# The second norm's rows move from VectorE to ScalarE, and the gate products ahead of the next transposes

### Which function is being tuned?

```python
x = x + gnn(layernorm(x))     # 1250 rows of 768, 20000 edges, 12 heads of 64
h2 = layernorm(x)             # the second norm
scores = softmax(h2 @ gate_w.T)          # 32 experts, the best two of each row
x = x + sum of the two experts' outputs, weighted   # 3 layers and a last one, gelu between
```

### Which lines change?

VectorE no longer writes the normalised rows. It makes the reciprocal of the root and its product with the negative mean (`scales`), and ScalarE writes the rows from the two (`norm2`, an Identity with a scale and a bias for each row). VectorE runs one tile ahead with `x1_sum`. TensorE does the gate products of tile t-1 ahead of the transposes of tile t. ScalarE's loop has a new order: squares of t+1, copies of t-1, rows of t, scores of t-1. The reciprocals of the first tile come as an instruction of their own, and ScalarE runs one root on a constant ahead of the loop, which loads the table.

```diff
@@ GpSimd
             pool.wait_ge(rden_ready, 1)
-            for t in range(NT):
+            scale(0)
+            pool.wait_ge(rden_ready, 2)
+            for t in range(1, NT):
                 scale(t)
@@ VectorE
-            v.reciprocal(rden[:, :, :], rden[:, :, :]).then_inc(rden_ready, 1)
+            v.reciprocal(rden[:, 0, :], rden[:, 0, :]).then_inc(rden_ready, 1)
+            v.reciprocal(rden[:, 1:NT, :], rden[:, 1:NT, :]).then_inc(rden_ready, 1)
...
-                    dve.wait_ge(h2_ready, t - 1)
+                    dve.wait_ge(nmr_ready, t - 1)
+                    dve.wait_ge(sq_ready, t - 1)
...
-            def norm2(t):
-                dve.wait_ge(h2_ready, t)
+            def scales(t):
                 dve.wait_ge(sd2_ready, t + 1)
-                link(v.reciprocal(rstd[:, :], sd2[:, t % 2:t % 2 + 1]))
                 if t >= 2:
 
-                    dve.wait_ge(h2_turned, t - 1)
-                    dve.wait_ge(h2_out[t % 2], t // 2 * 16)
-                v.tensor_scalar(xg[t % 2].rearrange("p (c q) -> p q c", c=C6),
-                                base[:, t].rearrange("p (q c) -> p q c", c=C6),
-                                nmean[:, t % 2:t % 2 + 1], rstd[:, 0:1], ALU.add, ALU.mult).then_inc(h2_ready, 1)
+                    dve.wait_ge(h2_ready, t - 1)
+                link(v.reciprocal(rs2[:, t % 2:t % 2 + 1], sd2[:, t % 2:t % 2 + 1]))
+                v.tensor_tensor(nmr[:, t % 2:t % 2 + 1], nmean[:, t % 2:t % 2 + 1], rs2[:, t % 2:t % 2 + 1], ALU.mult)\
+                    .then_inc(nmr_ready, 1)
...
+            x1_sum(0)
             for t in range(NT):
-                x1_sum(t)
-                if t:
-                    norm2(t - 1)
-                if t >= 3:
-                    largest(t - 3)
+                if t + 1 < NT:
+                    x1_sum(t + 1)
+                scales(t)
+                if t >= 2:
+                    largest(t - 2)
+                if t in (4, 7):
+                    choices((t - 4) // 3)
                 if t in (5, 8):
-                    choices(t // 3 - 1)
-                if t in (6, 9):
-                    positions(t // 3 - 2)
+                    positions((t - 5) // 3)
             z9 = NT - 1
-            norm2(z9)
-            largest(NT - 3)
             largest(NT - 2)
@@ ScalarE
+            def norm2(t):
+                act.wait_ge(nmr_ready, t + 1)
+                if t >= 2:
+
+                    act.wait_ge(h2_turned, t - 1)
+                    act.wait_ge(h2_out[t % 2], t // 2 * 16)
+                a.activation(xg[t % 2].rearrange("p (c q) -> p q c", c=C6),
+                             base[:, t].rearrange("p (q c) -> p q c", c=C6), ACT.Identity,
+                             bias=nmr[:, t % 2:t % 2 + 1], scale=rs2[:, t % 2:t % 2 + 1]).then_inc(h2_ready, 1)
...
+            a.activation(sd[:, :], eps[:, :], ACT.Sqrt)
             deviation2(0)
...
             for t in range(NT):
                 if t + 1 < NT:
                     deviation2(t + 1)
-                else:
-                    logits(t - 1)
-                act.wait_ge(h2_turned, t + 1)
-                for i in range(2 if t < NT - 1 else 1):
-                    a.activation(xgT[t % 2][:, 3 * i:3 * i + 3, :],
-                                 duo[:, i, 0:3 * P].rearrange("p (c n) -> p c n", c=3), ACT.Copy)\
-                        .then_inc(h2T_ready, 1)
-                if 1 <= t < NT - 1:
+                if t:
+                    copies(t - 1)
+                norm2(t)
+                if t:
                     logits(t - 1)
+            copies(NT - 1)
             logits(NT - 1)
@@ TensorE
-            for t in range(NT - 1):
+            for t in range(NT):
                 if t + 2 < NT:
                     residual(t + 2)
                 if t in (5, 8):
                     ranks(t // 3 - 1)
-                turn2(t)
                 if t:
                     gates(t - 1)
-            gates(NT - 2)
-            turn2(NT - 1)
+                turn2(t)
```

More of the change, by code:

```diff
@@ L223, in gnn_moe_kernel @@
         sd2 = sb("sd2", [P, 2])
+        rs2 = sb("rs2", [P, 2])
+        nmr = sb("nmr", [P, 2])
         iota_p = sb("iota_p", [P, P], F16)
@@ L301, in gnn_moe_kernel @@
          w_ready, mult_done, edge_done, agg_added, wide_iota, wide_step, attention_done, small_turned,
-         smallT_ready, rden_ready, res_done, scaled, summed, x1_ready, mean2_ready, sq_ready, sd2_ready, h2_ready,
+         smallT_ready, rden_ready, res_done, scaled, summed, x1_ready, mean2_ready, sq_ready, sd2_ready, nmr_ready, h2_ready,
          h2_turned, h2T_ready, logits_done, logits_read, maxed, maxed_index, ex_in,
@@ L315, in gnn_moe_kernel @@
              "w_ready mult_done edge_done agg_added wide_iota wide_step attention_done small_turned "
-             "smallT_ready rden_ready res_done scaled summed x1_ready mean2_ready sq_ready sd2_ready h2_ready "
+             "smallT_ready rden_ready res_done scaled summed x1_ready mean2_ready sq_ready sd2_ready nmr_ready h2_ready "
              "h2_turned h2T_ready logits_done logits_read maxed maxed_index ex_in "
@@ L1310, in deviation2, with copies @@
                              scale=1.0 / F).then_inc(sd2_ready, 1)
+            def norm2(t):
[6 more added lines that the diff above has]
+                             bias=nmr[:, t % 2:t % 2 + 1], scale=rs2[:, t % 2:t % 2 + 1]).then_inc(h2_ready, 1)
+            def copies(t):
+                act.wait_ge(h2_turned, t + 1)
+                for i in range(2 if t < NT - 1 else 1):
+                    a.activation(xgT[t % 2][:, 3 * i:3 * i + 3, :],
+                                 duo[:, i, 0:3 * P].rearrange("p (c n) -> p c n", c=3), ACT.Copy)\
+                        .then_inc(h2T_ready, 1)
+            a.activation(sd[:, :], eps[:, :], ACT.Sqrt)
             deviation2(0)
```

### Where does the old version spend its time?

The page is one execution under the profiler, slowest core; times in us unless marked ns, Lnnn a source line. Parts: engine busy times, 40 slices in busy tenths (PEclk is TensorE's granted clock), DMA queues, the critical chain, the costliest instruction groups (busy, mean ns, idle before and its releaser), DMA issues.

```text
span 648.2 us, 9932 instructions
## 1 busy us (share of the span) xinstructions
PE 576.1 (89%) x3131; PEld 428.3 (66%) x3131; DVE 380.2 (59%) x819; ACT 227.1 (35%) x589; POOL 283.3 (44%) x371
## 2 busy tenths in 40 slices
PE   0883899999999999977984999999999999999892
PEld 0772455555555555557974888888888888888450
DVE  3787689789889899979965222222222222221287
ACT  1563334934334334215522333333333333333100
POOL 2304777777777777239345133333333333321100
PEclk9995799999999999987865999999999999999855
DMA  8864999998988998431265499999999999992395
GB/s 255 300 263 147 313 314 312 360 369 311 312 308 280 320 309 310 134 126 78 99 228 169 154 317 336 335 316 332 312 334 323 329 329 328 318 334 90 121 413 209
DMA packets 58872, 175.77 MB, mean 271 GB/s; under 512 B 10271, under 2 KB 27063, under 8 KB 58323
## 3 DMA queue, kind: packets, MB, share of 16 engines
q1 hardware_dynamic: 38995, 95.90, 42.2%
q0 software_dynamic: 17680, 79.05, 34.4%
q10 hardware_dynamic: 2160, 0.37, 0.3%
HBM read 160.64 MB, written 24.45 MB: 286 GB/s over the span
## 4 chain that ended last, share of the span: by engine, by line
PE 71%; DVE 13%; issue 6%; POOL 4%; DMA 3%; ACTq 1%; ACT 1%; DVEq 0%; POOLq 0%
PE bank L1488 26%; PE bank L1673 14%; PE bank L1640 13%; PE bank L1647 9%; PE duo L1415 4%; POOL ring L530 4%; DMA ring<-edge_rows,si 2%; DVE xs L1179 2%; PE bank L1590 2%; PE bank L1621 2%; DVE bns L651 2%; DVE ring L948 1%; DVE aggw L927 1%; DVE xs L1067 1%; DVE aggw L671 1%
## 5 line engine op out<-in xcount | busy, mean ns | idle before, releaser
L1488 PE MATMUL bank<-ring,ohr 128*128 128x390 f32 x628 | 211.1, 498 | 4.8 <-DVE ring L794 4.8
L530 POOL DMA_INDIRECT ring<-edge_rows,si x157 | 157.5, 1003 | 80.4 <-PE bank L1488 32.8
L1488 PEld LDWEIGHTS bank<-ring,ohr 128*128 128x128 f32 x628 | 119.8, 192 | 91.5 <-issue 8.9
L794 DVE TENSOR_TENSOR ring<-ring,duo 128x780 f32<-128x780 f32 x157 | 147.0, 957 | 1.2 <-ACT duo L1255 1.2
L593 POOL DMA_INDIRECT y<-ring,so x32 | 32.6, 1019 | 157.4 <-DVE ring L1088 149.8
L1081 DVE TENSOR_SCALAR ring<-bank,bT 128x128 f32<-128x128 f32 x64 | 22.2, 350 | 109.5 <-PE bank L1647 107.0
L1415 PE MATMUL duo<-ident,ring 128*128 128x128 f32 x312 | 47.9, 295 | 18.8 <-DVE ring L948 8.5
L1088 DVE TENSOR_SCALAR ring<-bank,slot_v 128x384 f32<-128x384 f32 x32 | 19.8, 618 | 74.9 <-PE bank L1673 74.9
L1415 PEld LDWEIGHTS duo<-ident,ring 128*128 128x128 f32 x312 | 39.0, 153 | 21.9 <-DVE ring L948 10.2
L1244 ACT ACTIVATE ohr<-iota_p,ndm 128x128 f32<-128x128 f16 x157 | 49.6, 387 | 6.6 <-DVE flags L759 6.6
L1640 PE MATMUL bank<-ring,aggw 128*128 128x128 f32 x384 | 46.3, 278 | 0.0
(11 more groups left out here) (220 smaller groups left out, 771.3 us busy)
## 6 DMA issues: line engine op xcount, KB each, us to landing
aggw<-in_L_ffn_W SPq DMA_DIRECT2D x16, 768.0 KB, 4.7
aggw<-in_L_ffn_Wl SPq DMA_DIRECT2D x16, 768.0 KB, 10.1
aggw<-in_L_ffn_W SPq DMA_DIRECT2D x32, 256.0 KB, 6.5
ring<-y SPq DMA_DIRECT2D x9, 768.0 KB, 9.3
ring<-in_L_ffn_W SPq DMA_DIRECT2D x8, 768.0 KB, 4.8
ring<-in_L_ffn_Wl SPq DMA_DIRECT2D x8, 768.0 KB, 10.0
hres<-in_L_ffn_W SPq DMA_DIRECT2D x8, 768.0 KB, 4.8
hres<-in_L_ffn_Wl SPq DMA_DIRECT2D x8, 768.0 KB, 10.1
```

The costliest lines, as they stand in the source:

```text
L530: g.indirect_dma_start(ring[:, j % SLOTS * FX:(j % SLOTS + 1) * FX], None, h_dram, bass.IndirectOffsetOnAxis(si[:, j:j + 1], 0), bounds_ch ...
L794: v.tensor_tensor(G[:, k, :, 1:DX], G[:, k, :, 1:DX], w.unsqueeze(2).broadcast_to([P, H, D1]), ALU.mult).then_inc(mult_done, 1)
L1488: ins = T.matmul(pair(g, i), ohr[:, j % SLOTS, :], G[:, j % SLOTS, i * HH:(i + 1) * HH, 1:DX], start=(j == GROUPS[g]), stop=(j == GROUPS[g ...
```

### What were the times without the change?

| what | us |
|---|---|
| profiled execution, its own time | 649.95 |
| span of that execution in the trace | 648.2 |
| TensorE busy over the span | 576.1 (89%) |
| VectorE busy over the span | 380.2 (59%) |
| ScalarE busy over the span | 227.1 (35%) |
| reciprocals of all ten tiles ahead of the first tile (L919) | 0.90 |
| load of the root's table, ahead of the first root (L1309) | 1.28 |
| read of the squares' sum (L1306), each tile | 0.19 |
| root (L1309), each tile | 0.30 |
| copy of the gate scores (L1316), each tile | 0.20 |
| transposes, residual, gate products of one tile, where slow | 1.33 to 1.54, 2.53 to 2.77, 2.31 to 2.74 |

### What was predicted before the run?

VectorE was taken to set the pace between the graph attention and the first expert; 3 us over seven tiles, 0.5 at the start and 1 to 2 at the end gave 4.5 to 5 us less: 645 us, range 640.5 to 649.5.

### Faster or slower?

Change in run time: +1.0%.

The changed kernel takes 656.30 us (median of 6 runs, 653.98 to 658.71), against 649.51 us for the kernel before (6 runs): a ratio of 1.0104, 95% interval 1.0087 to 1.0121. It is slower by 1%, and its runs spread wider than those of before. The profiled execution took 656.06 us, its span is 654.3 us.

What follows compares the result with a forecast made beforehand.

Steps and rivals of the forecast that it cites:

- The step that failed: Between graph attention and first expert: new order closes a ring of about 4.1 us a tile, gaining 0.4 us a tile.
- The row pass: ScalarE's new pass over 768 elements, writing the normalised rows, priced like its squares at 0.93 us.
- The start: First tile: root's table and most of a reciprocal leave the way, second tile's squares come first; 0.5 us gained.
- The end: Last tiles: gate products of tile 8 ahead of the last transposes, TensorE waiting less; 1 to 2 us back.
- three gains: 3 us over seven tiles, 0.5 us at the start, 1 to 2 us at the end.
- The way to slower that was named: TensorE stays at half clock, some 6.6 us a tile for three or four tiles, about 654 us; slower 0.14.
- That VectorE was the limit: Between graph attention and first expert VectorE sets the pace; 8.5 of TensorE's 8.8 us idle are for its rows.

### Why was the prediction wrong?

The main cause of the slowdown is the order of ScalarE's work: the squares of tile t+1 ahead of the copies of tile t-1, beside gate products and residual products in TensorE's own order. Swapping only that order, so that the copies come first, took the changed kernel from 656.3 to 646.3 us, which is 3.5 us under the kernel before (649.75 beside it). By the loops, the order ties two tiles into one serial ring through three engines; the chain that ended last goes round it, and TensorE's wait for the copies fell from 6.2 to 1.7 us with the swap. That the order is the cause is shown by the swap. How the 10 us divide between the ring's waits and the half clock that TensorE ran at is not shown.

**The step that failed.** The forecast found a ring of gate products, copy of the scores, squares and root, copies of the transposed rows, and next gate products, and priced it at 4.1 us a tile. It took the squares to be ready to start. They aren't: the squares wait for VectorE's sum, the sum waits for the residual products, and those stand on TensorE behind the gate products and transposes of earlier tiles. So the round is residual products of t+2, sum of t+2, squares of t+2, copies of t, gate products of t, transposes of t+1, residual products of t+4. The changed kernel's chain shows it at 11.0 and 9.7 us for two tiles. From the transposes of tile 3 to those of tile 9 a tile took 5.13 us, against 4.66 before. At the forecast's 4.1 us these six tiles would have taken 24.6 us and not 30.8: that is 6.2 us of the 11.3 by which the forecast was off. In the kernel before, by the orders of its loops, the same path returns three tiles on, since the squares stood ahead of the copies of the tile just one behind.

This reading of the loops is argued; what was measured is two ways of opening the ring. With the residual products issued a tile earlier and ScalarE's order as changed, the kernel took 649.4 us; there TensorE ran at full clock through the first tiles, where 5.3 us of the gain lie. With the copies ahead of the squares, and the residual products as changed, it took 646.3 us. VectorE's wait for the residual products, none in the kernel before and 8.9 us in the changed one, is not the measure of the ring: it was still 6.8 us at 646.3 us, and only 1.7 us with the rows back on VectorE, at 655.1 us.

**The row pass** was priced like the squares, 0.93 us, and measured 1.71 us. That was mis-sized: where ScalarE works back to back (with the residual products a tile earlier) its work is 3.8 us a tile and not the 3.5 of the forecast. And yet it is not the main cause, for in the fastest variant, at 646.3 us, the pass is still 1.73 us. With the rows back on VectorE and all else as changed the kernel took 655.1 us, but there VectorE was full.

**The start** was forecast at 0.5 us and gave 0.4: the first transposes began at 293.75 instead of 294.11 us. The squares of the second tile stand ahead of the first rows, as the forecast had it.

**The end** was to give back 1 to 2 us, with the last gate products at full clock. It gave none: they ran at 2.77 us, half clock, and from the last tile's transposes to the last slots it took 9.24 us against 9.22. (The forecast's three gains of 3, 0.5 and 1 to 2 us add up to 4.5 to 5.5 us, a little more than the 4.5 to 5 it stated.)

**The way to slower that was named**, half clock through the first tiles, was there: between 300 and 310 us TensorE was granted 0.54, with 10.00 us busy of 10. The forecast priced it at 6.6 us a tile for three or four tiles and gave it about 654 us; the first two tiles took 6.3 us each, and from the transposes of tile 0 to those of tile 3 it took 17.25 us against 13.43. That is 3.8 of the 6.3 us that the changed kernel lost against the kernel before in the two traces. How these 3.8 us divide between clock and ring is not settled. That 654 us came near the measured 656.3 is in part luck: fewer tiles were so slow than it assumed, and the ring's loss in the later tiles, 2.9 us, was not in it.

Nor is the clock of the first tiles what the swap gave back in the main: with the copies ahead of the squares the first tile was as slow as in the changed kernel, 6.3 us, and the trace is 9.3 us shorter all the same: 7.7 us between tiles 3 and 9, 2.7 between 0 and 3, less 1.1 at a later start. Some of the 7.7 us is clock too. On the chain between tiles 3 and 9 the changed kernel's products take longer than at full clock (transposes 1.54 us instead of 0.88, residual products 2.27 instead of 1.34, gate products 2.77 instead of 1.52) by 5.2 us in all, those of the fastest variant by 1.6. From these rows, an estimate: at most 3.6 of the 7.7 us are clock. The changed kernel's own runs spread over 4.7 us.

**That VectorE was the limit** was read rightly: 8.5 us of TensorE's waits were for its rows, and with the copies ahead of the squares and ScalarE writing the rows a tile between 3 and 9 takes 3.86 us instead of 4.66. With the residual products a tile ahead in both, the rows on VectorE cost 653.3 us, with VectorE busy 9.5 us of 10, and on ScalarE 649.4 us. So moving the rows was worth something, and the order that came with it cost more.

### To carry to other kernels

When work moves between in-order engines, write down for each engine which tile each step of its loop is at, and follow the waits until they come back to the same engine; count how many tiles later that is, and divide the round's time by it. In this kernel a tile of lead for one step (the squares ahead of the copies, the sum ahead of the rows) was taken from another's slack. A new wait between two engines that never waited for each other is a place to start, but follow the chain from it: here one such wait, VectorE's for the residual products, stayed at 6.8 us in the fastest variant, and the one that fell with the time was TensorE's for the copies.

### What did the hardware show that was not expected?

- ScalarE's Identity over 128x768 elements, with a scale and bias for each row, and with one side scattered, took 1.71 us with scattered writes and 1.77 us with scattered reads; its squares of as many elements in plain order took 0.93 us. Which of the two, the scatter or the scale and bias, makes it long wasn't separated. VectorE wrote the same scattered rows in 1.29 us on average, and in 1.11 to 1.22 us once GpSimd had done dividing the attention's sums. The Trainium skill (Trainium Architecture — The Big Picture, The five engines, in one table) has simple arithmetic down as what ScalarE is not for, with VectorE up to about three times faster for each element. The trace agrees in direction; the factor here is 1.3, or about 1.5 without GpSimd's dividing beside it.
- VectorE's product of a single column took 1.03 to 1.05 us as long as GpSimd divided the attention's sums, and 0.16 to 0.18 us after; the reciprocal of a single column beside it took 0.15 to 0.16 us all along. The Trainium skill (GPSIMD Engine Reference, Specifications) says that GpSimd shares its SBUF interfaces with VectorE and contends with its instructions that have two SBUF inputs. The trace agrees: the product has two and the reciprocal one. The number of inputs isn't all, though: in the kernel before VectorE's row write, with one such input and two scalars for each row, took 1.17, 1.86 and 1.90 us in the first three tiles, beside the dividing.
- TensorE was busy without a break from 294 to 309 us and stayed at a granted clock of 0.50 for all of it (the lower of its two levels, 1.2 GHz), after four microseconds of waiting. In the kernel before, after a wait of like length, the clock was back at 1.00 by 300 us; with the copies ahead of the squares TensorE was busy likewise and the clock was back by 305 us. Why is open.
